# Value products of an attention kernel gathered in groups of four key tiles, with seven probability buffers and three weight slots

## The chip, the cores and the metric

The kernel runs on the 8 cores of one Trainium2 chip. Each core takes one of eight images and computes it whole; the cores exchange nothing. The metric is the device time in microseconds (us) of the slowest core. In the texts, PE is TensorE, DVE is VectorE, ACT is ScalarE, POOL is GpSimd, SP is SyncE, PSUM is the memory into which PE writes (8 banks, each 128 x 512 f32), and the other engines read it from there.

## The reference

Two attention layers, one after the other, on an input x of 8 images with 512 channels and 1024 positions. Per layer and image:

```
h   = group_norm(x, 32 groups) * gamma + beta
q,k,v = h @ Wqkv + bias                # 8 heads of 64 channels
p   = softmax(q k / 8) over the keys   # 1024 x 1024 per head
o   = p v
x   = x + o @ Wo + bo
```

The second layer has the columns of Wqkv in another order; the host sorts them, so that the kernel treats both layers alike.

## The kernel before

**Number format.** Projections and scores are made of pairs of fp32r numbers, a high part and a low part, so one product is three matmuls (helper `three`, line 934) or, for the scores, two (lines 1083 and 1088). The probabilities and v are plain f32; for one matmul the trace shows two records there.

**Stages of a layer.** `start` normalizes h in four channel tiles (kt 0 to 3), and PE accumulates the projections of pair 0 (q, k; in the second layer v of two tiles too) in six banks while the tiles of h arrive. `mixed` then makes the rest of v and the first maxima. Then come the 8 heads. After the last head the output projection (`out_part`) runs, while DVE already forms the statistics of the next layer.

**One head** has 8 steps j, one for each tile of 128 keys. In step j PE makes the scores of both halves of the 1024 queries (`scores`, lines 1083 and 1088, into three score banks in turn), ACT takes exp of each into a probability buffer (line 649), and PE multiplies the probabilities with v (`values`, line 1098: two matmuls of 64 columns each that run side by side). POOL, and DVE for tile 1 (for all in the last head), add up the probabilities for the denominators (lines 530 and 836).

**The order of PE's work is written out by hand.** `EVEN_STEPS`, `ODD_STEPS` and `LAST_STEPS` (lines 126 to 128) say for each step which other work stands in four places: before the scores of half 0, between the two scores, behind the scores, and at the end, behind the value products. M is one product of half a tile for the maximum of the next head (line 996; DVE reduces it in line 714), so MM is one tile; Q and K are projections of the next pair of heads (line 934; 12 matmuls each item; ACT makes two high parts, line 579, and two copies, lines 587 and 589, DVE two low parts, line 706); D is the denominator product (line 1014); R turns the maxima of a half into a row (line 1002), and waits for `mcol` (line 722), which DVE makes behind the last maximum of that half. These items take three work banks in turn. Before PE writes a bank, `claim` waits until the bank's former item has been drained by its engine.

The value products stand where `VALUES_AT` puts them: behind the scores of the odd steps, for the two tiles that lie two and one steps back. Step 1 of a head thus does the last tile of the head before and its own tile 0.

**Other orders by hand.** DVE adds tile 1 of an even head ahead of the fourth maximum of step 1 (`ADD_AT`), makes the reciprocals of the former head's denominators in steps given by `RECIP_AT` (line 843), and normalizes the former head behind the maxima of step 5 in even heads and step 4 in odd ones (`NORMALIZE_AT`, line 857). ACT takes Q and K items of a step behind its two exp. An exp that reuses a probability buffer waits until the value product and the sum of its former tile are made (lines 641 to 647).

**Weights.** Sixteen chunks of 512 KB (8 per layer: QK0, WV0, WV1, QK1, QK2, QK3, WO0, WO1) are loaded by SP into two stages, and split by ACT (high part, line 554) and POOL (low part, line 492) into four slots; chunk c takes slot c mod 4, so its split waits until chunk c-4 has been used. `SPLIT_AT` gives the steps; WV1 of the second layer is split at the layer boundary, behind the use of WO0.

**The start of the second layer.** POOL goes through `POOL_START[1]` in order: splits, the rstd of each channel tile (line 498), and the low parts of h (line 504) for tiles 0 to 2. DVE makes the low parts that POOL does not (`DVE_LOWS`, line 776), all of them behind the gain and shift of tile 3 (lines 758 and 761, which wait for POOL's rstd of tile 3). ACT makes the high parts and the whole h tile by tile (lines 567 and 571). PE waits for the low part of each half tile ahead of its k product.

Of the kernel before, what the change touches and what calls it, by code (L numbers as in the profile page):

```python
# [27 lines left out]
JT = T // P  # L28
# [17 lines left out]
QK0, WV0, WV1, QK1, QK2, QK3, WO0, WO1 = range(8)  # L46
CHUNKS = 8
QK_CHUNK = [QK0, QK1, QK2, QK3]
SLOTS, STAGES = 4, 2
PROBS = 5  # L50


STACK = [0, 2, 0, 1, 0, 2, 0, 1]
# [12 lines left out]
def max_pair(head, tile):  # L66
    return [("max", head, tile * HALVES + n) for n in range(HALVES)]
# [16 lines left out]
def mixed(layer):  # L84

    items = []
    for word in MIX[layer].split():
        kind, n = word[0], int(word[1])
        if kind == "v":
            items.append((("v", n, 0), OUT_BANKS[1 - n % 2]))  # L90
        elif kind == "m":
            items.extend(zip(max_pair(0, n), MIX_BANKS[n]))
        else:

            first = HALVES * layer * HEADS * JT
            items.append((("mrow", 0, n), SCORE_BANKS[(first + 1 + n) % 3]))
    return items
# [16 lines left out]
def act_start(layer):  # L114
    return start_order(ACT_START[layer])
# [15 lines left out]
def head_slots():  # L131
    heads = []
    for h in range(HEADS):
# [4 lines left out]
        for step in LAST_STEPS if h == LAST else ODD_STEPS if h % 2 else EVEN_STEPS:  # L138
# [31 lines left out]
POOL_START = [  # L170
    [("rstd", 0, 0), ("w", QK0, 0), ("low", 0, 0), ("rstd", 1, 0), ("w", QK0, 1), ("low", 0, 1), ("low", 1, 1), ("rstd", 2, 0),
     ("low", 1, 0), ("low", 2, 0), ("low", 2, 1), ("rstd", 3, 0), ("w", WV0, 0), ("w", WV0, 1), ("w", WV1, 0), ("w", WV1, 1)],
    [("w", CHUNKS + WV1, 0), ("rstd", 0, 0), ("w", CHUNKS + WV1, 1), ("low", 0, 0), ("rstd", 1, 0), ("low", 0, 1), ("low", 1, 0),
     ("rstd", 2, 0), ("low", 1, 1), ("low", 2, 0), ("rstd", 3, 0), ("low", 2, 1)]]
POOL_LOWS = [[(kt, n) for what, kt, n in order if what == "low"] for order in POOL_START]
DVE_LOWS = [[(kt, n) for kt in range(KT) for n in range(HALVES) if (kt, n) not in lows] for lows in POOL_LOWS]

# [8 lines left out]

VALUES_AT = [[], [2, 1]] * (JT // 2)


SPLIT_AT = {(0, 3): QK1, (1, 3): QK2, (3, 3): QK3, (4, 2): WO0, (5, 3): WO1,
            (6, 5): CHUNKS + QK0, (7, 3): CHUNKS + WV0}

O_HIGH_AT = {(2, JT - 1): 0, (4, JT - 1): 1, (LAST, 0): 2}
O_LOW_AT = {(2, JT - 1): 0, (4, JT - 1): 1, (LAST, 3): 2}
# [30 lines left out]
def of(order, *kinds):  # L227
    return [i for i in order if i[0] in kinds]
# [40 lines left out]
def build(nc, x, weights, params, y):  # L269
    ctx = ExitStack()  # L270

    def sb(name, shape, dt=F32):
        return ctx.enter_context(nc.sbuf_tensor(name, shape, dt))
# [4 lines left out]
    with ctx:  # L278
# [13 lines left out]

        probs = [sb(f"probs{i}", [P, T]) for i in range(PROBS)]
        sum_dve = sb("sum_dve", [P, T])
# [19 lines left out]
        rstd = sb("rstd", [P, KT])  # L314
# [85 lines left out]
        def steps(layer, h, j):  # L400

            return (layer * HEADS + h) * JT + j + 1

        def probs_of(layer, h, j):
            return probs[(steps(layer, h, j) - 1) % PROBS]

# [137 lines left out]
        def _(act):  # L544
            sc = nc.scalar

            def w_high(chunk, n):
                stage, slot = chunk % STAGES, chunk % SLOTS
                if n == 0:

                    act.wait_ge(w_loaded[stage], 16 * (chunk // STAGES + 1))
                    if chunk >= SLOTS:
                        act.wait_ge(*chunk_used(chunk - SLOTS))
                sc.copy(w_hi[:, slot, half_of(n)], w_stage[stage][:, half_of(n)]).then_inc(w_hi_made, 1)  # L554

            def whole_w_high(chunk):
                for n in range(HALVES):
                    w_high(chunk, n)

            def normalize_h(layer, kt):  # L560

                act.wait_ge(shifts_made, layer * KT + kt + 1)
                if layer > 0 and kt >= 2:
                    act.wait_ge(outs_filled, layer * len(OUT_ITEMS))
                for n in range(HALVES):
                    affine = dict(bias=shift[:, kt:kt + 1], scale=gain[:, kt:kt + 1])
                    sc.activation(h_hi[:, kt, half_of(n)], x_res[:, kt, half_of(n)], ACT.Identity,  # L567
                                  **affine).then_inc(h_hi_made, 1)
                    if layer > 0:

                        sc.activation(probs[kt][:, half_of(n)], x_res[:, kt, half_of(n)], ACT.Identity,
                                      **affine).then_inc(h_whole_made, 1)
# [42 lines left out]
            def start(layer):  # L615
                if layer == 0:
                    whole_w_high(QK0)
                    act.wait_ge(par_loaded, 16)
                for kt in range(KT):
                    normalize_h(layer, kt)  # L620
                    if layer == 0 and kt in (1, 2):
                        whole_w_high(WV0 if kt == 1 else WV1)
                places = SUMMED_BANK | dict(mixed(layer))
                for kind, a, n in act_start(layer):
                    if kind == "hi":
                        filled(layer, a)
                        qk_high(layer, a, n, bank[places[a]])
                    elif kind == "copy":
                        qk_copy(layer, a, n)
                    else:  # L630
                        take(layer, (kind, a, n), bank[places[kind, a, n]])
# [7 lines left out]
            def exp(layer, h, j, n):  # L639
                g = HALVES * (steps(layer, h, j) - 1) + n  # L640
                before = steps(layer, h, j) - PROBS
                if n == 0 and before > 0:
# [19 lines left out]
            for layer in range(LAYERS):  # L662
                start(layer)
                turn = 0
                for h in range(HEADS):
                    for j in range(JT):
                        before, between, behind, end = SLOTS_OF[h][j]
                        place = {}
                        for item in before + between + behind + end:
                            place[item] = bank[WORK_BANKS[turn % 3]]  # L670
                            turn += 1
                        early = before + between + of(behind, "mrow")
                        for item in early:
                            if for_act(item):
                                take(layer, item, place[item])
                        exp(layer, h, j, 0)
                        if (h, j) != (0, 0):
                            beside(layer, *divmod(h * JT + j - 1, JT), 1)
                        exp(layer, h, j, 1)
                        for item in behind + end:  # L680
                            if for_act(item) and item not in early:
                                take(layer, item, place[item])
                        beside(layer, h, j, 0)
                beside(layer, LAST, JT - 1, 1)
                for n in range(HALVES):
                    o_high(layer, PAIRS - 1, n)
                if layer + 1 < LAYERS:
                    whole_w_high((layer + 1) * CHUNKS + WV1)

        @block.vector  # L690
        def _(dve):
# [227 lines left out]
        def _(pe):  # L919
# [204 lines left out]
            for layer in range(LAYERS):  # L1124
                start(layer)
                turn = 0
                for h in range(HEADS):
                    for j in range(JT):
# [11 lines left out]
                        for item, place in behind:  # L1140
                            fill(layer, item, place)
                        for back in VALUES_AT[j]:
                            if j >= back:
# [75 lines left out]
```

## Time and profile before

| | |
|---|---|
| median of 3 runs | 559.01 us (558.93 to 559.11) |
| span of the profiled execution, slowest core (core 1) | 557.5 us |
| spans of the eight cores in it | 554.4 to 557.5 us |
| mean granted TensorE clock of the two dies | 0.996 and 0.995 |
| DVE, ACT, POOL busy | 388.2, 300.0 and 261.3 us |
| PE busy | 535.8 us |

The profile gives a span, from the first instruction to the last; the execution's own time isn't recorded beside it, and the median of the runs stands 1.5 us above that span. Times in rows are us from the span's start, and ns where said. A busy PE overlaps its matmuls, so the distance from one start to the next tells what a matmul costs, not its duration. A bracket at a row's end is the idle time of the engine before it, and what ended it; waits that fit under PE's overlapping matmuls have none.

### The profile page before, as it was taken

What the parts mean: (1) busy time and instruction counts of PE and PEld (TensorE: products, weight loads), DVE (VectorE), ACT (ScalarE), POOL (GpSimd) and SP (SyncE); (2) the same over time, 40 slices, a digit from 0 to 9 for tenths busy, and PEclk for the clock granted to TensorE, in tenths of its full rate; (3) what the DMA queues carried; (4) which work ended last, traced back from release to release, by engine and by line L of the source; (5) the groups of instructions that cost most, each with busy time, mean ns of one, the idle gap of its engine ahead of it and who ended that gap; (6) DMA issues with size and microseconds to landing.
All of it is one profiled execution on the core that took longest, in us unless ns stands there. A gap on an engine that the chain in (4) does not pass through costs nothing.

```text
span 557.5 us, 6536 instructions; the slowest of 8 cores (554.4 to 557.5 us)
## 1 busy us (share of the span) xinstructions
PE 535.8 (96%) x2320; PEld 304.3 (55%) x2320; DVE 388.2 (70%) x567; ACT 300.0 (54%) x517; POOL 261.3 (47%) x148
## 2 busy tenths in 40 slices
PE   1889999999999999999999999999999999999997
PEld 1667647444744464444678764744474446444465
DVE  5755773876687768759785767387768776875773
ACT  2335557645855585465136835764586558545510
POOL 5630083658176908483044007465817690847000
PEclk9989999999999999999999999999999999999999
DMA  7120010100010100031010001010001000000004
GB/s 225 41 77 0 1 38 0 58 1 19 0 59 1 56 1 19 1 92 40 2 38 1 0 1 38 1 58 1 19 1 56 1 20 1 19 1 20 0 0 152
DMA packets 8960, 16.18 MB, mean 29 GB/s; under 512 B 2144, under 2 KB 5216, under 8 KB 8928
## 3 DMA queue, kind: packets, MB, share of 16 engines
q1 hardware_dynamic: 8640, 15.47, 9.5%
q8 instruction: 19, 0.31, 0.2%
q10 hardware_dynamic: 288, 0.29, 0.1%
q14 instruction: 13, 0.11, 0.1%
HBM read 10.51 MB, written 2.10 MB: 23 GB/s over the span
## 4 chain that ended last, share of the span: by engine, by line
PE 92%; DVE 3%; DMA 2%; POOL 1%; issue 1%; ACT 1%; SPq 0%; POOLq 0%
PE bank L934 30%; PE bank L1098 21%; PE bank L1083 15%; PE bank L1088 11%; PE bank L996 10%; PE bank L1002 2%; DMA w_stage<-weights 2%; PE bank L1014 1%; DVE gain L758 1%; POOL h_lo L504 1%; DVE mx L714 1%; DVE shift L761 1%; ACT h_hi L567 0%; POOL rstd L498 0%; PE bank L1022 0%
## 5 line engine op out<-in xcount | busy, mean ns | idle before, releaser
L714 DVE TENSOR_REDUCE mx<-bank 128x1 f32<-128x512 f32 x256 | 164.4, 683 | 66.7 <-PE bank L996 65.5
L649 ACT ACTIVATE probs<-bank 128x512 f32<-128x512 f32 x256 | 143.4, 597 | 99.8 <-PE bank L1088 98.7
L530 POOL TENSOR_TENSOR sum_pool<-sum_pool,probs 128x1024 f32<-128x1024 f32 x68 | 161.4, 2374 | 8.1 <-ACT probs L649 3.7
L1098 PE MATMUL bank<-probs,v_sb 128*64 128x512 f32 x512 | 124.4, 605 | 0.0
L530 POOL TENSOR_TENSOR sum_pool<-sum_dve,probs 128x1024 f32<-128x1024 f32 x14 | 33.1, 2366 | 192.3 <-ACT probs L649 176.0
L1083 PE MATMUL bank<-q_hh,k_lh 128*128 128x512 f32 x256 | 115.5, 451 | 0.0
L1088 PE MATMUL bank<-q_lm,k_h 65*128 65x512 f32 x256 | 101.8, 398 | 0.0
L1083 PEld LDWEIGHTS bank<-q_hh,k_lh 128*128 128x128 f32 x256 | 48.1, 188 | 57.4 <-issue 30.1
L934 PE MATMUL bank<-h_hi,w_hi 128*128 128x512 f32 x160 | 66.0, 413 | 2.3 <-DVE h_lo L776 2.3
L934 PE MATMUL bank<-h_hi,w_lo 128*128 128x512 f32 x160 | 64.7, 405 | 0.0
L934 PE MATMUL bank<-h_lo,w_hi 128*128 128x512 f32 x160 | 64.4, 402 | 0.0
L996 PE MATMUL bank<-k_h,q_hh 64*128 64x512 f32 x136 | 63.5, 484 | 0.0
L1098 PEld LDWEIGHTS bank<-probs,v_sb 128*64 128x64 f32 x512 | 30.8, 136 | 53.4 <-issue 30.0
L492 POOL TENSOR_TENSOR w_lo<-w_stage,w_hi 128x512 fp32r<-128x512 f32 x32 | 43.6, 1377 | 34.5 <-ACT w_hi L554 34.5
L996 PE MATMUL bank<-k_lh,q_hh 64*128 64x512 f32 x120 | 58.2, 493 | 0.0
L1088 PEld LDWEIGHTS bank<-q_lm,k_h 65*128 65x128 f32 x256 | 48.6, 190 | 5.6 <-issue 0.4
L996 PEld LDWEIGHTS bank<-k_h,q_hh 64*128 64x128 f32 x136 | 23.9, 183 | 48.4 <-DVE mx L714 26.8
L706 DVE SCALAR_TENSOR_TENSOR q_lm<-bank,par,q_hh 64x512 fp32r<-64x512 f32 x32 | 23.8, 748 | 28.7 <-ACT q_hh L579 28.2
L934 PEld LDWEIGHTS bank<-h_hi,w_hi 128*128 128x128 f32 x160 | 31.4, 196 | 9.3 <-DVE h_lo L776 2.7
L934 PEld LDWEIGHTS bank<-h_lo,w_hi 128*128 128x128 f32 x160 | 31.4, 196 | 7.1
L934 PEld LDWEIGHTS bank<-h_hi,w_lo 128*128 128x128 f32 x160 | 31.5, 197 | 6.4
L607 ACT ACTIVATE q_lm<-bank 1x512 fp32r<-1x512 f32 x32 | 18.7, 586 | 29.0 <-PE bank L1002 28.8
(74 smaller groups left out, 619.7 us busy)
## 6 DMA issues: line engine op xcount, KB each, us to landing
w_stage<-weights SPq DMA_DIRECT2D x16, 512.0 KB, 4.1
recips<-dens SPq DMA_DIRECT2D x96, 32.0 KB, 1.9
y<-x_res SPq DMA_DIRECT2D x8, 256.0 KB, 3.0
x_res<-x SPq DMA_DIRECT2D x3, 512.0 KB, 10.8
x_res<-x ACTq DMA_DIRECT2D x1, 256.0 KB, 3.6
x_res<-x SPq DMA_DIRECT2D x1, 256.0 KB, 3.4
par<-params ACTq DMA_DIRECT2D x1, 28.0 KB, 7.7
```

Of the source, the lines that this page charges most:

```text
L492: gp.tensor_tensor(w_lo[:, slot, half_of(n)], w_stage[chunk % STAGES][:, half_of(n)], w_hi[:, slot, half_of(n)].bitcast(F32), ALU.subtract ...
L530: gp.tensor_tensor(sum_pool[:, :], (sum_dve if first else sum_pool)[:, :], probs_of(layer, h, tile)[:, :], ALU.add).then_inc(adds_pool, 1)
L607: sc.activation(q_lm[STACK[a]][D:D + 1, half_of(n)], ps[0:1, :], ACT.Copy, scale=-1.0).then_inc(act_drained, 1)
L649: sc.activation(probs_of(layer, h, j)[:, half_of(n)], bank[SCORE_BANKS[g % 3]][:, :], ACT.Exp, scale=SCALE).then_inc(exps_done, 1)
L706: v.scalar_tensor_tensor(out=out, in0=ps[rows, :], scalar=bias, in1=hi.bitcast(F32), op0=ALU.add, op1=ALU.subtract).then_inc(dve_drained, 1)
L714: v.reduce_max(mx[:, t, n:n + 1], ps[:, :], axis=AX.X).then_inc(dve_drained, 1)
L934: done = mm(out, a, b, start=(first and i == 0), stop=(last and i == 2))
L996: mm(out[:, :], q_hh[s][rows, t * P:(t + 1) * P], keys[:, half_of(half)], start=True, stop=True).then_inc(filled_dve, 1)
L1002: done = mm(out[0:1, t * P:(t + 1) * P], mcol[:, n * 4 + t:n * 4 + t + 1], ident_r[:, :], start=True, stop=True)
L1083: mm(out, k_lh[s][:, keys], q_hh[s][:, half], start=True, stop=False)
L1088: mm(out, k_h1[s][:, keys], q_lm[s][:, half], start=False, stop=True).then_inc(scores_made, 1)
L1098: done = mm(o_ps[h % 2][rows_of(half), :], v_sb[:, j, h * D:(h + 1) * D], probs_of(layer, h, j)[:, half_of(half)], start=(j == 0), stop=(j ...
```

## The change

`VALUES_AT` puts the value products behind the scores of steps 3 and 7 alone, for the four tiles that lie four to one steps back. The probability buffers go from five to seven, the weight slots from four to three, so that chunk c waits for the use of chunk c-3. With three slots WV0 of the second layer can be split only once WO0 has been used: its split leaves step 3 of the last head and takes the place that WV1's had at the layer boundary (ACT behind the last o_high, POOL first in its start order). The split of WV1 moves into the start of the second layer: on ACT behind the normalization of channel tile 2, on POOL behind the low part of tile 1, its first half ahead of the rstd of tile 3. The low parts of channel tile 2 leave POOL for DVE. The orders of the other items in the steps stay as they are.

```
@@ line 49
-SLOTS, STAGES = 4, 2
-PROBS = 5
+SLOTS, STAGES = 3, 2
+PROBS = 7
@@ POOL_START[1], line 173
-    [("w", CHUNKS + WV1, 0), ("rstd", 0, 0), ("w", CHUNKS + WV1, 1), ("low", 0, 0), ("rstd", 1, 0), ("low", 0, 1), ("low", 1, 0),
-     ("rstd", 2, 0), ("low", 1, 1), ("low", 2, 0), ("rstd", 3, 0), ("low", 2, 1)]]
+    [("w", CHUNKS + WV0, 0), ("rstd", 0, 0), ("w", CHUNKS + WV0, 1), ("low", 0, 0), ("rstd", 1, 0), ("low", 0, 1), ("low", 1, 0),
+     ("rstd", 2, 0), ("low", 1, 1), ("w", CHUNKS + WV1, 0), ("rstd", 3, 0), ("w", CHUNKS + WV1, 1)]]
@@ line 189
-VALUES_AT = [[], [2, 1]] * (JT // 2)
+VALUES_AT = [[], [], [], [4, 3, 2, 1]] * (JT // 4)
@@ SPLIT_AT, line 193
-            (6, 5): CHUNKS + QK0, (7, 3): CHUNKS + WV0}
+            (6, 5): CHUNKS + QK0}
@@ ACT, start, line 620
                     if layer == 0 and kt in (1, 2):
                         whole_w_high(WV0 if kt == 1 else WV1)
+                    elif layer > 0 and kt == 2:
+                        whole_w_high(layer * CHUNKS + WV1)
@@ ACT, end of a layer, line 688
-                    whole_w_high((layer + 1) * CHUNKS + WV1)
+                    whole_w_high((layer + 1) * CHUNKS + WV0)
```

## Rows read from the trace of the kernel before

**Rows 1.** The page: the chain that ended last, its shares by engine.

```profile
PE 92%; DVE 3%; DMA 2%; POOL 1%; issue 1%; ACT 1%; SPq 0%; POOLq 0%
```

**Rows 2.** Timeline of PE, head 0, layer 0, step 1: start us, us, engine, line.

```profile
68.50 1.08 PE L1098 MATMUL bank<-probs,v_sb 128*64 128x512 f32 x4
69.51 0.50 PE L1083 MATMUL bank<-q_hh,k_lh 128*128 128x512 f32 x1
```

**Rows 3.** Timeline of PE, head 3 (odd), layer 0, steps 1 to 3.

```profile
152.48 1.94 PE L1098 MATMUL bank<-probs,v_sb 128*64 128x512 f32 x8
154.35 0.50 PE L1083 MATMUL bank<-q_hh,k_lh 128*128 128x512 f32 x1
...
156.70 0.40 PE L1083 MATMUL bank<-q_hh,k_lh 128*128 128x512 f32 x1
```

**Rows 4.** Timeline of ACT, the same stretch of head 3.

```profile
155.20 1.08 ACT L649 ACTIVATE probs<-bank 128x512 f32<-128x512 f32 x2
156.17 0.62 ACT L554 CAST w_hi<-w_stage 128x512 fp32r<-128x512 f32 x1
```

**Rows 5.** Timeline of PE, then of DVE, head 3, steps 5 and 6.

```profile
163.14 1.94 PE L1098 MATMUL bank<-probs,v_sb 128*64 128x512 f32 x8
...
166.77 0.50 PE L1083 MATMUL bank<-q_hh,k_lh 128*128 128x512 f32 x1
...
163.01 0.65 DVE L722 TENSOR_TENSOR mcol<-mx 128x4 fp32r<-128x4 f32 x1
163.58 1.40 DVE L857 TENSOR_TENSOR o_nat<-bank,recips 64x512 f32<-64x512 f32 x2
165.01 2.68 DVE L714 TENSOR_REDUCE mx<-bank 128x1 f32<-128x512 f32 x4
```

**Rows 6.** Timeline of PE, then of DVE, head 4 (even), steps 1 and 2.

```profile
175.22 1.94 PE L1098 MATMUL bank<-probs,v_sb 128*64 128x512 f32 x8
...
178.75 0.50 PE L1083 MATMUL bank<-q_hh,k_lh 128*128 128x512 f32 x1
...
175.93 1.22 DVE L836 TENSOR_TENSOR sum_dve<-probs 128x1024 f32<-128x1024 f32 x1
177.06 0.68 DVE L714 TENSOR_REDUCE mx<-bank 128x1 f32<-128x512 f32 x1
```

**Rows 7.** Timeline of PE, then of DVE, head 4, step 5.

```profile
185.97 1.94 PE L1098 MATMUL bank<-probs,v_sb 128*64 128x512 f32 x8
187.84 0.50 PE L996 MATMUL bank<-k_h,q_hh 64*128 64x512 f32 x1
...
185.29 1.82 DVE L714 TENSOR_REDUCE mx<-bank 128x1 f32<-128x512 f32 x3
```

**Rows 8.** Timeline of PE, then of ACT, last head, layer 0, steps 1 to 3.

```profile
253.29 1.08 PE L1098 MATMUL bank<-probs,v_sb 128*64 128x512 f32 x4
...
250.62 0.60 ACT L649 ACTIVATE probs<-bank 128x512 f32<-128x512 f32 x1
```

**Rows 9.** Timelines of ACT, POOL, DVE and PE, start of the second layer.

```profile
299.08 0.80 ACT L571 ACTIVATE probs<-x_res,shift,gain 128x512 f32<-128x512 f32 x1
...
299.86 0.56 POOL L498 TENSOR_TENSOR rstd<-veps,minus_half 128x1 f32<-128x1 f32 x1
...
300.45 1.24 DVE L758 TENSOR_TENSOR gain<-rstd,par 128x1 f32<-128x1 f32 x1 [2.52 <-POOL rstd L498]
301.72 0.22 DVE L761 SCALAR_TENSOR_TENSOR shift<-gmean,gain,par 128x1 f32<-128x1 f32 x1
303.60 0.69 DVE L776 TENSOR_TENSOR h_lo<-probs,h_hi 128x512 fp32r<-128x512 f32 x1 [1.66 <-ACT probs L571]
...
300.46 0.39 PE L934 MATMUL bank<-h_hi,w_hi 128*128 128x512 f32 x1
```

**Rows 10.** The page: groups of instructions by line (busy us, mean ns).

```profile
L492 POOL TENSOR_TENSOR w_lo<-w_stage,w_hi 128x512 fp32r<-128x512 f32 x32 | 43.6, 1377 | 34.5 <-ACT w_hi L554 34.5
```

**Rows 11.** Window 30 to 40: busy PE, PEld, DVE, ACT, POOL; clock; DMA share, GB/s.

```profile
30.00:40.00 10.00, 7.73 (x27) 5.91 (x26) 5.74 (x7) 4.08 (x6) 2.84 (x3) 0.83 0.32 107
```

## The prediction

> **What bounds the kernel now.** I read the chain that ended last first, then the timelines of PE, and of the engine that PE's next bank or operand comes from, around each value group that moves. The chain is 92% PE [rows 1], so PE's own order sets the time: work that leaves PE is gained, and a wait that appears in its stream is lost, unless other PE work stands there. The reader is to see that the value groups are that other work. A group is 1.87 us in which PE needs neither a work bank nor a score bank, and in several places the engines behind PE use just this time to catch up.
>
> **What grouping saves.** The group of one tile in the first head takes from 68.50 to 69.51, 1.01 us [rows 2]; a group of two from 152.48 to 154.35, 1.87 us [rows 3]. One tile more is 0.86, so opening a group costs 0.15. A group of four is then 0.15 + 4 x 0.86 = 3.59 us. Each head has four groups before and two after, so 16 heads open 32 fewer: 32 x 0.15 = 4.8 us saved, with nothing lost if no wait appears. In each head I now shift PE's stream in before's clock: a removed group takes 1.87 away less the wait that it uncovers, and a doubled group adds 3.59 - 1.87 = 1.72.
>
> **Odd heads (1, 3, 5), step 1.** The removed group follows the two K projections at 152.48. Their end also starts ACT's last high parts and copies, which don't move; only then comes exp of step 2, at 155.20, two exps in 1.08 us, so the first is done at about 155.8 [rows 4]. The last score of step 3 is the fourth after the projections, and its bank (three in turn) is the one that this exp frees. It starts at 156.70 now [rows 3]; without the group it would be ready at 154.83 and starts at about 155.86. The shift is -0.84 instead of -1.87: 1.03 us are uncovered.
>
> **Odd heads, step 5.** The removed group starts at 163.14. Behind it stands an R item that needs `mcol`, which DVE makes from 163.01 for 0.65, then it normalizes for 1.40, and only from 165.01 does it reduce the two banks of step 5, four maxima in a row in 2.68 [rows 5]. Without the group R waits until 163.7, the scores of step 6 follow, and the two M items behind them take the banks of step 5: the second is free at 165.01 + 2 x 0.67, some 166.35. PE is at the next score at 166.77, where it is now [rows 5]. DVE had exactly filled the group's time. The shift is 0.
>
> An odd head comes to -0.84 + 1.72 + 0 + 1.72 = +2.60; six of them, +15.6 us. The repeat is the same in heads 1 and 5 and in the second layer, so one stretch stands for six.
>
> **Even heads 2, 4, 6, step 1.** Ahead of the fourth maximum of step 1 DVE adds tile 1, 175.93 for 1.22; the maximum itself runs from 177.06 to 177.74 [rows 6]. The D item and two M items of step 2 follow the group; with D as seventh item of the head, the second M takes the fourth maximum's bank. With the group gone PE gets there at about 176.45 (it is 1.87 ahead of 178.31, the start of both M items, 0.44 before the score at 178.75), waits until 177.8 and starts the next score at 178.22 instead of 178.75 [rows 6]: shift -0.53, 1.34 us uncovered. In head 0 there is no D, the banks fall otherwise, and the maximum needed is an earlier one: nothing to speak of is uncovered.
>
> **Even heads, step 5.** Behind the group, which starts at 185.97, stand two M items. Their banks come from three maxima that DVE reduces from 185.29 to 187.11; the second M needs the second of them, done at 186.5 [rows 7]. So the M pair ends its start at 186.6 instead of 187.84 [rows 7]: shift -1.24, 0.63 uncovered. Without DVE's reciprocals (head 0) it is about 0.1.
>
> An even head comes to -0.53 + 1.72 - 1.24 + 1.72 = +1.67; six, +10.0. In the first head of a layer the first group has one tile only, and by the same steps it comes to (-1.01 + 0.19) + 0.86 + (-1.87 + 0.13) + 1.72, about 0.
>
> **Last heads.** ACT puts two o_high between its exps, so the last exp of step 1 ends at 251.22 [rows 8]; without the group the first score of step 3 waits for the bank of this exp, the second for the next exp's, some 0.5 later (two exps in 1.08 [rows 4]); one score on, at about 252.35, the value products can start, which is 253.29 now [rows 8]: shift -0.94. In the second half almost all is gained: -0.94 + 1.72 - 1.87 + 1.72 = +0.6, less some 0.2 for scores that now follow on scores. Two of them, +0.8.
>
> **Layer boundary.** The split of WV0 takes WV1's place and is done long before PE asks; the loads have their stage free early, on SP's queue too; with the freed split in the last head POOL and ACT only have less to do. Costed at nothing, covered by work of several us. WV1's split is different. ACT's last normalization of tile 2 ends at 299.88 [rows 9]; the high part, 0.62 [rows 4], fits into ACT's idle time, until 300.5. POOL then makes the low half, 1.38 on average [rows 10], to 301.9, and the rstd of tile 3 is queued behind it: it ends at 302.4, not 300.42 [rows 9]. The gain of tile 3 takes 1.24, the shift 0.22 [rows 9]: 303.95. Only behind these does DVE make the low part of tile 2, 0.69 like that of tile 3 now [rows 9], to 304.65. PE needs it for the k product at 300.46 [rows 9]. Wait: 4.2 us. Tile 3's own part is ready by the time PE has done tile 2 (six items, some 4 us), so this is paid once. Seven probability buffers in place of five give exp and the sums more room, and cost nothing; every reuse still lies three steps behind its value product, as now.
>
> **The clock.** In the window from 30 to 40 us PE is busy 7.73 us, and the granted clock is 0.83 [rows 11]: after PE's idle time, about 2.3 us in one piece, a stretch ran at the lower level, 1.2 instead of 2.4 GHz, and 10 x 0.17 = 1.7 us were lost. The idle time at the boundary is longer, so I take 1.7 us more; 0 would be the other end. The Trainium skill says the same in "TensorE: Matmul & The Clock Gate", section "Why this matters for your kernels": idle gaps between bursts of matmuls let the clock fall. By this rule the term stands; the waits of a microsecond within the heads would not bring it.
>
> **Sum.** 15.6 + 10.0 + 0.8 + 4.2 + 1.7 = 32.3 us over the profiled span of 557.5 us, so a span of 589.8; the median of the runs, 559.01, stands 1.5 above the span, and the forecast is 591 us.
>
> **Rivals.**
> (a) The uncovered waits are smaller. For: waits that fit under overlapping matmuls carry no idle time in the profile, so places where DVE seems to hold PE may have some tenths of slack, and the sharpest case, step 5 of odd heads, rests on a queue in which DVE's normalization could come out elsewhere. Against: the stretch repeats alike. If that place gave back its 1.87 us in six heads, the time would be 591 - 11 = 580 us.
> (b) The other side: faster. Grouping saves 4.8 us; if the waits above don't appear, because a doubled group lets DVE and ACT get so far ahead that the next three steps run on stock, and the boundary alone costs its 4.2 without clock loss, the time is 559 - 4.8 + 4.2 = 558.4; with that wait hidden too, 554 us. It decides at the work banks: PE can hold only three items undrained, so stock beyond three can't exist, and this speaks against it. The Trainium skill has the rule for this side, in "TensorEngine Tiling (Array Packing)", section "Key Properties": a change of tiling mode drains TensorE. Row and rule agree on the 0.15; by the rule alone the 32 changes fewer give a gain.
> (c) More: a wait delays the next item for DVE, that one the next R item, and the short even heads also meet the reciprocals' transfers late. One more wait of 0.6 us in twelve heads gives 591 + 7 = 598 us, and the boundary could pass its delay to the first maxima of the second layer.
>
> **Chances.** As forecast, 585 to 597: 0.65. Rival (a), 570 to 585: 0.18. Rival (c), over 597: 0.09. Rival (b), faster by over 0.2% (a measurement of this kernel can tell that much from no change): 0.05; within 0.2%: 0.03. So faster 0.05, same 0.03, slower 0.92. The range goes from 577, which takes in most of (a), to 598.
>
> **What would show it.** In the changed kernel: value groups of about 3.6 us; PE idle ended by DVE's `mx` behind steps 1 and 5 of even heads and by `mcol` and `mx` in step 6 of odd heads; a score of step 3 in odd heads that starts right behind the exp of step 2; heads 1, 3 and 5 some 2.6 us longer than now, 2, 4 and 6 some 1.7, head 0 unchanged; one idle time of about 4 us at the start of the second layer, ended by DVE's `h_lo`, and a lower clock behind it. Heads that get shorter would make the forecast wrong; so would a boundary without that gap.

## The result and the profile after

The changed kernel takes 650.74 us (four runs, 649.37 to 650.88) beside 559.05 us of the kernel before on the same chip: 1.163 times as long, 95% interval 1.162 to 1.165. Any of these kernels also has slower executions, in which the cores of one die show a lower granted clock than the others; ratios and comparisons below leave them out. Forecast were 591.0, range 577 to 598. The direction is right; the forecast is 60 us too low, and the measured time lies far outside the range. From here a head is counted from its first exp to the first exp of the next, "half clock" is 1.2 instead of 2.4 GHz.

The head of the page of the changed kernel, its line of the granted clock, and its chain that ended last (92% PE before, [rows 1]):

```profile
span 648.9 us, 6535 instructions; the slowest of 8 cores (644.3 to 648.9 us)
...
PEclk9989999779867986899997999867997889787999
...
PE 75%; DVE 13%; issue 4%; ACT 4%; POOL 2%; DMA 1%; ACTq 0%; POOLq 0%; DVEq 0%
```

DVE now holds 13% of the chain instead of 3%, so waits for it have appeared. But the clock's line says more: it had a digit under 9 only in the third slice before, and now has them all along. The mean granted clock is 0.90 on every core, before 0.99 to 1.00. A lost tenth of 649 us is some 65 us.

The windows of two heads (us; then busy PE, PEld, DVE, ACT, POOL with instructions; granted clock; DMA share; GB/s). Before, head 3 and head 4 of the first layer:

```profile
139.50:172.90 33.40, 33.40 (x148) 18.81 (x146) 24.89 (x35) 22.11 (x38) 17.79 (x9) 1.00 0.08 25
172.90:193.90 21.00, 20.90 (x96) 9.33 (x95) 15.66 (x23) 12.06 (x23) 16.46 (x9) 1.00 0.13 36
```

The changed kernel, the same heads:

```profile
153.70:195.40 41.70, 38.90 (x148) 21.01 (x146) 24.95 (x35) 22.14 (x38) 16.56 (x8) 0.84 0.06 20
195.40:221.90 26.50, 24.76 (x96) 10.71 (x95) 17.71 (x23) 12.18 (x22) 17.52 (x8) 0.87 0.10 30
```

The same 148 and 96 matmuls; PE is idle 2.8 and 1.7 us where it was idle 0 and 0.1, and busy 5.5 and 3.9 us longer for the same work. The wait is the smaller part; the slower work is the larger. Cut into pieces of 2 us, head 3 shows where (the changed kernel, same columns):

```profile
165.70:167.70 2.00, 2.00 (x10) 1.39 (x9) 1.97 (x3) 1.83 (x4) 0.00 (x0) 1.00 0.00 0
167.70:169.70 2.00, 1.25 (x4) 0.44 (x4) 1.94 (x3) 1.95 (x4) 0.00 (x0) 1.00 0.06 16
169.70:171.70 2.00, 1.74 (x6) 0.78 (x8) 1.71 (x4) 2.00 (x5) 1.13 (x1) 0.78 0.18 49
171.70:173.70 2.00, 2.00 (x6) 0.47 (x4) 0.88 (x2) 0.71 (x2) 2.00 (x2) 0.50 0.22 57
...
179.70:181.70 2.00, 0.62 (x7) 0.43 (x5) 2.00 (x2) 0.52 (x2) 1.92 (x2) 0.84 0.00 0
181.70:183.70 2.00, 1.59 (x5) 0.71 (x3) 1.94 (x4) 1.19 (x2) 1.87 (x1) 0.50 0.00 0
183.70:185.70 2.00, 2.00 (x4) 0.78 (x3) 1.39 (x3) 0.00 (x0) 0.00 (x0) 0.50 0.02 4
...
191.70:193.70 2.00, 2.00 (x12) 0.42 (x6) 0.00 (x0) 0.00 (x0) 0.00 (x0) 1.00 0.00 0
```

Twice a gap in PE's work, and twice, from about its end on, a granted clock of 0.50 although PE is busy again: for 3.4 us at the first gap, for 10.2 us at the second. The timeline of PE at these gaps, heads 3 and 4 (start, us, engine, line, what; in brackets the idle time before it and who ended it; lines from L622 on are 2 higher than before):

```profile
169.96 0.50 PE L1085 MATMUL bank<-q_hh,k_lh 128*128 128x512 f32 x1 [1.01 <-ACT probs L651]
...
181.31 0.58 PE L1004 MATMUL bank<-ident_r,mcol 128*1 128x128 f32 x4 [1.38 <-DVE mcol L724]
...
183.25 0.79 PE L998 MATMUL bank<-k_h,q_hh 64*128 64x512 f32 x1 [0.41 <-DVE mx L716]
...
200.29 0.50 PE L998 MATMUL bank<-k_lh,q_hh 64*128 64x512 f32 x1 [0.85 <-DVE mx L716]
...
217.15 0.40 PE L1004 MATMUL bank<-ident_r,mcol 128*1 128x128 f32 x4 [0.80 <-DVE mcol L724]
217.48 3.65 PE L1100 MATMUL bank<-probs,v_sb 128*64 128x512 f32 x16
221.06 0.50 PE L1085 MATMUL bank<-q_hh,k_lh 128*128 128x512 f32 x1
```

These are the waits forecast, at the places forecast and near their size: behind the exp in step 3 of an odd head 1.01 (forecast 1.03), in its step 6 1.38 + 0.41 (1.87), in an even head 0.85 (1.34) and 0.80 (0.63, though by another release: `mcol`, not `mx`). A value group of four takes 217.48 to 221.06, 3.58 (forecast 3.59). Not every wait is followed by half clock: no even head shows any behind the 0.80. At half clock the first matmul behind the gap lasts 0.79 where the same form takes 0.50.

**The ledger**, from the two profiled executions (557.5 to 648.9 us, +91.4). "Half clock" is half of the time spent at 0.50, which is the most that it can have cost, since in part of it PE would have waited anyway.

| part | grew by | half clock at most | left | forecast without clock |
|---|---|---|---|---|
| six odd heads | 49.2 | 39.3 | 9.9 | 15.6 |
| six even heads | 33.3 | 20.5 | 12.8 | 10.0 |
| last heads and boundary | 7.5 | 3.4 | 4.1 | 5.0 |
| first heads, start | 1.3 | 0 | 1.3 | 0 |
| sum | 91.3 | 63.2 | 28.1 | 30.6 |

At the boundary (the changed kernel's timelines of POOL, DVE and PE) the rstd stands behind the weight half, and what follows stands behind the rstd, as forecast; PE is idle 3.92 us (forecast 4.2):

```profile
342.32 1.26 POOL L492 TENSOR_TENSOR w_lo<-w_stage,w_hi 128x512 fp32r<-128x512 f32 x1 [3.83 <-ACT w_hi L554]
343.54 0.55 POOL L498 TENSOR_TENSOR rstd<-veps,minus_half 128x1 f32<-128x1 f32 x1
...
344.12 1.21 DVE L760 TENSOR_TENSOR gain<-rstd,par 128x1 f32<-128x1 f32 x1 [4.35 <-POOL rstd L498]
345.50 1.29 DVE L778 TENSOR_TENSOR h_lo<-probs,h_hi 128x512 fp32r<-128x512 f32 x2
...
346.33 0.77 PE L936 MATMUL bank<-h_hi,w_hi 128*128 128x512 f32 x1 [3.92 <-DVE h_lo L778]
```

### The profile page after: what moved, and what is told of

Same layout as the page of the kernel before. It is cut to its first block, busy times and chain, and to the rows that moved or that the text cites. A ratio compares the mean times of both kernels' runs of the same rounds, so it can differ in the third digit from the quotient of the medians.

```text
span 648.9 us, 6535 instructions; the slowest of 8 cores (644.3 to 648.9 us)
## 1 busy us (share of the span) xinstructions
PE 594.0 (92%) x2320; PEld 328.7 (51%) x2320; DVE 402.6 (62%) x569; ACT 301.1 (46%) x517; POOL 256.1 (39%) x146
## 4 chain that ended last, share of the span: by engine, by line
PE 75%; DVE 13%; issue 4%; ACT 4%; POOL 2%; DMA 1%; ACTq 0%; POOLq 0%; DVEq 0%
PE bank L936 25%; PE bank L1100 22%; PE bank L1085 10%; PE bank L998 9%; PE bank L1090 7%; DVE mx L716 5%; DVE mcol L724 2%; ACT k_h L579 1%; DVE gain L760 1%; DVE o_nat L859 1%; DVE sum_dve L838 1%; ACT probs L651 1%; PE bank L1004 1%; DMA x_res<-x 1%; DVE dens L845 1%
## 5 line engine op out<-in xcount | busy, mean ns | idle before, releaser
L1100 PE MATMUL bank<-probs,v_sb 128*64 128x512 f32 x512 | 144.2, 714 | 0.0
L1085 PE MATMUL bank<-q_hh,k_lh 128*128 128x512 f32 x256 | 123.7, 483 | 7.6 <-ACT probs L651 7.6
L1090 PE MATMUL bank<-q_lm,k_h 65*128 65x512 f32 x256 | 110.1, 430 | 0.0
L1085 PEld LDWEIGHTS bank<-q_hh,k_lh 128*128 128x128 f32 x256 | 51.7, 202 | 63.6 <-issue 31.9
L1100 PEld LDWEIGHTS bank<-probs,v_sb 128*64 128x64 f32 x512 | 40.3, 165 | 85.2 <-issue 72.9
L998 PE MATMUL bank<-k_h,q_hh 64*128 64x512 f32 x136 | 71.5, 543 | 2.4 <-DVE mx L716 2.4
L998 PE MATMUL bank<-k_lh,q_hh 64*128 64x512 f32 x120 | 66.1, 559 | 5.7 <-DVE mx L716 5.1
L492 POOL TENSOR_TENSOR w_lo<-w_stage,w_hi 128x512 fp32r<-128x512 f32 x32 | 42.0, 1330 | 48.1 <-ACT w_hi L554 48.1
L1090 PEld LDWEIGHTS bank<-q_lm,k_h 65*128 65x128 f32 x256 | 52.9, 207 | 5.8 <-issue 0.4
L998 PEld LDWEIGHTS bank<-k_h,q_hh 64*128 64x128 f32 x136 | 26.5, 202 | 54.7 <-DVE mx L716 27.4
```

The lines of the kernel that those rows point to most:

```text
L492: gp.tensor_tensor(w_lo[:, slot, half_of(n)], w_stage[chunk % STAGES][:, half_of(n)], w_hi[:, slot, half_of(n)].bitcast(F32), ALU.subtract ...
L998: mm(out[:, :], q_hh[s][rows, t * P:(t + 1) * P], keys[:, half_of(half)], start=True, stop=True).then_inc(filled_dve, 1)
L1085: mm(out, k_lh[s][:, keys], q_hh[s][:, half], start=True, stop=False)
L1090: mm(out, k_h1[s][:, keys], q_lm[s][:, half], start=False, stop=True).then_inc(scores_made, 1)
L1100: done = mm(o_ps[h % 2][rows_of(half), :], v_sb[:, j, h * D:(h + 1) * D], probs_of(layer, h, j)[:, half_of(half)], start=(j == 0), stop=(j ...
```

## The experiments

**Theory:** each uncovered wait costs itself, and often a stretch at half clock as well; the parts of the change add up. **Rivals:** (A) the long value groups lower the clock by themselves; (B) the weights or the seven buffers do it; (C) the waits alone cost the 91 us, the clock being a symptom. The runs split the change in two, then place by place, then take the waits away.

**1. The groups alone, in the kernel before.**

```diff
-VALUES_AT = [[], [2, 1]] * (JT // 2)
+VALUES_AT = [[], [], [], [4, 3, 2, 1]] * (JT // 4)
```

> The kernel before with one line changed: value products in groups of four at steps 3 and 7; five buffers, four slots and the old order of the weights stay. Theory (uncovered waits in the heads, and these waits bring the clock down): of the 91.7 us the heads hold all but some 8, so about 642 us (636 to 648), the granted clock again near 0.90, heads 1, 3, 5 some 8 us longer than before and 2, 4, 6 some 6. Rival (the clock falls because of the weights' part, whose idle time of 4 us starts it, or three slots delay the heads): the heads cost only their forecast 26 us, about 585 us, clock above 0.98.

Measured: 653.55 to 665.61 us in four executions, above the 636 to 648 expected. Its cores differ; two of them in the profile:

```profile
core 4: 663.7 us, clock 0.843
...
core 6: 640.0 us, clock 0.906
```

The cores lie far apart, so only core 6 is compared closely, whose clock is near that of the changed kernel (0.906 beside 0.900): there the heads are as in the changed kernel (odd 41.4 to 41.8, even 25.6 to 26.8 us), and its span is 82.5 us above the 557.5 of before. The heads' part of the ledger is 49.2 + 33.3, also 82.5. So the heads' loss needs neither the seven buffers nor the new order of the weights; the slower cores have long stretches at a granted clock of 0.81 besides (core 4: 105 us from 276.28 on), which core 6 has not.

**2. The rest of the change without the groups** (buffers, slots, weights): the changed kernel with `VALUES_AT` of before.

> The changed kernel with value products in groups of two as before; seven buffers, three slots, and the new order of the weights stay. Theory: one idle time of about 4 us at the start of the second layer and a stretch at half clock behind it (6.8 us of it cost 3.4), so 559 + 7.5 = 566.5 us (564 to 569), every head as long as before. Rival: the weights' part is what starts the low clock in the heads: over 600 us.

Measured: 566.52 us, ratio 1.012 (1.009 to 1.014), with one idle time of 3.86 us at the boundary and 6.8 us at half clock from its last microsecond on; every head is as long as before. Rival (B) is out for the heads: this part is 7.5 of the 91 us, all at the boundary. Forecast for this part were 4.2 + 1.7 = 5.9.

**3. The groups with narrow maxima.** DVE reduces only 128 of 512 columns of each score bank, so the true maximum is left out and most of DVE's late releases fall away.

```diff
-v.reduce_max(mx[:, t, n:n + 1], ps[:, :], axis=AX.X).then_inc(dve_drained, 1)
+v.reduce_max(mx[:, t, n:n + 1], ps[:, 0:128], axis=AX.X).then_inc(dve_drained, 1)
```

> As e1_groups_alone, but every maximum of DVE is taken over the first 128 of its 512 columns (the shift in front of exp is left smaller than the true maximum; nothing else is left out), so that DVE drains a work bank in some 0.3 us instead of 0.68. Theory (DVE's waits and the clock that follows them): the waits in even heads and in step 6 of odd heads go, only ACT's wait of 1 us in step 3 of odd heads stays: 559 - 4.8 + 6 = about 560 us (553 to 572), clock above 0.97. Rival (long value groups of column tiles are themselves what lets the clock fall): clock still near 0.90 and over 600 us.

Measured: 596.42 us, and 611.64 in an execution in which one core ran 15 us longer than the rest; a miss: 553 to 572 were expected. The even heads came to 21.1 us at full clock, but in odd heads the wait for the exp stays. Two odd heads of this kernel, windows and PE at the exp's wait:

```profile
376.30:410.60 34.30, 33.00 (x148) 18.94 (x146) 16.78 (x33) 21.43 (x38) 19.03 (x9) 1.00 0.08 24
487.00:528.70 41.70, 39.02 (x148) 20.87 (x146) 21.48 (x35) 22.10 (x38) 18.14 (x9) 0.84 0.03 7
```

```profile
392.58 0.50 PE L1083 MATMUL bank<-q_hh,k_lh 128*128 128x512 f32 x1 [1.00 <-ACT probs L649]
...
503.31 0.50 PE L1083 MATMUL bank<-q_hh,k_lh 128*128 128x512 f32 x1 [1.00 <-ACT probs L649]
```

Both heads wait the same 1.00 us for the exp. One keeps full clock and takes 34.3 us; in the other the clock falls, further waits appear under it, and it takes 41.7. Four of six odd heads went the second way. So the size of a single wait does not decide it, and this is against (C): the same wait costs 1 us or 8.

**4. Pairs, with a wait put in.** The kernel before; DVE does a reciprocal of 128x512 on data that nobody reads, ahead of the first maximum of step 5 in heads 1, 3 and 5.

```diff
...
+if h % 2 and h < LAST and (j, n) == (5, 0):
...
+    v.reciprocal(idle_work[:, :], idle_work[:, :]).then_inc(idle_made, 1)
```

> The kernel before, groups of two, with one more reciprocal of 128x512 on DVE (about 3.4 us, on a tile of its own) ahead of the first maximum of step 5 in heads 1, 3 and 5. It puts a wait for DVE into PE's stream without touching the value groups. Theory (waits lower the clock, with groups of two as well): each of the six heads is longer by the wait, some 2 to 3.5 us, and by more than that, because half clock stretches appear: 559 + 6 x 5 to 8 = 590 to 607 us, clock under 0.98. Rival (only long groups lower it): 571 to 580 us with the clock at 0.99 or more.

Measured: 602.76 us, ratio 1.077 (1.074 to 1.080). The profile, an odd head and the even head behind it, and PE's wait in the odd one:

```profile
146.80:187.80 41.00, 37.80 (x148) 20.24 (x146) 29.14 (x36) 22.22 (x39) 18.19 (x9) 0.88 0.07 20
187.80:208.70 20.90, 20.80 (x96) 9.30 (x95) 15.58 (x23) 11.98 (x23) 15.89 (x8) 1.00 0.13 38
```

```profile
176.37 0.79 PE L1004 MATMUL bank<-k_h,q_hh 64*128 64x512 f32 x1 [3.20 <-DVE mx L716]
```

An idle time of 3.20 us, then 10.2 us at half clock, and the head is 7.6 us longer, more than twice its wait. All six odd heads are like it. With the old groups of two, this rules (A) out as a necessary cause; the wait is longer than those of the changed kernel's heads, though, so it does not show that theirs suffice with pairs.

**5 to 8. The moves one by one**, each in the kernel before:

```diff
-VALUES_AT = [[], [2, 1]] * (JT // 2)
+def values_at(h, j):
+    moved = FIRST_MOVED if j < JT // 2 else SECOND_MOVED
+    if h in moved:
+        return [4, 3, 2, 1] if j % 4 == 3 else []
+    return [2, 1] if j % 2 else []
```

with `FIRST_MOVED` = (1, 3, 5) in run 5, (2, 4, 6) in run 6, and `SECOND_MOVED` the same in runs 7 and 8.

> The kernel before with one kind of move alone: in heads 1, 3 and 5 the value group of step 1 goes to step 3 (four tiles there); all else in pairs. By the sum on record 0.88 us a head, 5.3 us in all, 564.5 us, from a wait of PE for exp of 1.03 us in step 3. Theory (even a wait of 1 us can let the clock fall, in some heads and not in others, as the same wait did with narrow maxima): PE idle of 1.0 us in all six heads, and 0 to 5 us more in each, 566 to 590 us, with heads that differ among one another. Rival (1 us is too short to matter, as the prediction had it): 563 to 566 us, clock 0.995.

> The kernel before, in heads 2, 4 and 6 the value group of step 1 goes to step 3. By the sum on record 1.19 us a head, 7.1 us in all: 566 us, from a wait of 1.34 us for DVE's maxima behind its sum of tile 1, of which some 0.85 us is idle time without any matmul. Theory: 566 us if the clock stays, up to 3.4 us more for each head where it falls; 566 to 580. Rival (waits for a work bank are hidden, the prediction's rival a): under 562.

> The kernel before, in heads 1, 3 and 5 the value group of step 5 goes to step 7. By the sum on record all of 1.72 us a head is lost: 10.3 us, 569.5 us. Theory: this place has two waits close together (R for mcol, the next M for its bank), so the clock falls here in most heads and costs 3 to 5 us in each: 580 to 600 us. Rival (a) of the prediction (DVE's queue gives the 1.87 us back): 559 us or less.

> The kernel before, in heads 2, 4 and 6 the value group of step 5 goes to step 7. By the sum on record 0.48 us a head: 562 us (561 to 564); the wait is 0.63 us and hardly idle, so no half clock: clock 0.995 or more. Rival (mcol and the R item behind it take up to 0.8 us more, as in the changed kernel, and let the clock fall): 565 to 580 us.

| run | moved | time, us | per head by my steps | per head where the clock stayed full | half clock |
|---|---|---|---|---|---|
| 5 | first half, odd | 599.38 (1.065 to 1.079) | +0.88 | +4.3 | in four of six odd heads |
| 6 | first half, even | 570.64 and 597.47 | +1.19 | +0.9 to 1.2 | in three of six, 3.4 us each |
| 7 | second half, odd | 591.83 (1.054 to 1.063) | +1.72 | +1.0 to 1.4 with half of the time at half clock taken off | in all six, 6.8 to 10.2 us |
| 8 | second half, even | 568.80 (1.011 to 1.023) | +0.48 | +0.5 to 1.7 | none |

(In brackets the interval of the ratio; "by my steps" is the prediction's shift plus 1.72.) Run 6 agrees with the steps where the clock stays; of its two executions the second had two cores at a mean clock of 0.92, and the profile of the first shows the erratic part again: an idle time of 0.85 us in each of heads 2, 4 and 6, and the clock falls in three of these six. Run 7 is near, and in the range expected. Runs 5 (566 to 590 expected) and 8 (561 to 564) are not, and for one reason, seen at the last odd head of run 5, which kept full clock (DVE, POOL, PE):

```profile
527.89 2.22 DVE L729 TENSOR_TENSOR mcol<-mx 128x4 fp32r<-128x4 f32 x1
...
525.30 4.79 POOL L537 TENSOR_TENSOR sum_pool<-sum_pool,probs 128x1024 f32<-128x1024 f32 x2 [2.22 <-ACT probs L656]
...
530.26 0.40 PE L1009 MATMUL bank<-ident_r,mcol 128*1 128x128 f32 x4 [1.86 <-DVE mcol L729]
```

`mcol` is a maximum over 128 by 4 numbers, and here it takes 2.22 us. It ends at 530.11; POOL's second add ends at 525.30 + 4.79 = 530.09. PE waits for it. This head's other `mcol`, at 518.54, lasts 2.13 us and puts DVE's maxima off, and PE waits another 1.04 us for one of them; with the 1.00 for the exp that is nearly all of the +4.3. It is the same in [rows 5]. The 0.65 that I took for DVE's work ended at 163.66; POOL in the kernel before had three adds in a row from 161.26, and the first of them ended at 163.63, 2.37 after its start:

```profile
161.26 7.26 POOL L530 TENSOR_TENSOR sum_pool<-sum_pool,probs 128x1024 f32<-128x1024 f32 x3
```

The four moves cost 40.2, 11.5, 32.6 and 9.6 us beside the 559.19 of before on their chip, 94 together, while all groups moved at once cost the heads 82.5. So the last part of the theory does not hold: the parts do not simply add, since one move shifts what the next one meets.

**9 and 10. `mcol` in another form**, in the changed kernel and in the one before. One source instead of two:

```diff
-v.tensor_tensor(mcol[:, tiles], mx[:, tiles, 0], mx[:, tiles, 1], ALU.max).then_inc(maxima_made, 1)
+v.reduce_max(mcol[:, tiles], mx[:, tiles, :], axis=AX.X).then_inc(maxima_made, 1)
```

> The changed kernel with one instruction of DVE in another form: mcol, the larger of the two half maxima, by a reduce over its one SBUF operand in place of a tensor_tensor of two. In the traces mcol lasts 0.17 us when POOL is idle and up to 2.2 us when an add of POOL runs, and ends with that add; R, and PE with it, waits for it. Theory (mcol blocked by POOL's add is the second thing that the forecast took too small): mcol 0.2 us throughout, no idle time of PE ended by mcol, 15 to 35 us less than the 650 us, 615 to 635 us. Rival (its length is DVE's own, or DVE's queue): mcol as long as before, 645 to 652 us.

> The kernel before with the same edit to mcol. Its waits at mcol are few (0.1 us in head 4, hidden elsewhere), so both theories give nearly the time of before: 558 to 559.1 us, at most 1 us gained; slower only if the reduce of 128x8 takes longer than 0.65 us, or frees DVE so that it meets POOL elsewhere.

Measured: 620.41 and 623.09 us (ratio 1.112, 1.109 to 1.115), some 29 us less than the changed kernel; and 556.88 us in the kernel before (0.9955, 0.994 to 0.997), a gain of 0.45%. The second is more than the 1 us that was expected at most: odd heads are 0.3 us shorter, though the profile of the kernel before shows no idle time of PE there. All instances of `mcol`: least, median and longest in ns. Before, changed, run 9, run 10:

```profile
L722 DVE TENSOR_TENSOR mcol<-mx x32: 161/314/2282, 56.5 to 509.2; 128x4 fp32r<-128x4 f32 x32
```

```profile
L724 DVE TENSOR_TENSOR mcol<-mx x32: 161/1056/2132, 57.0 to 597.6; 128x4 fp32r<-128x4 f32 x32
```

```profile
L724 DVE TENSOR_REDUCE mcol<-mx x32: 161/161/163, 53.0 to 568.0; 128x4 fp32r<-128x8 f32 x32
```

```profile
L722 DVE TENSOR_REDUCE mcol<-mx x32: 160/161/164, 56.8 to 507.1; 128x4 fp32r<-128x8 f32 x32
```

The form with two sources takes up to 2.3 us and the other always 0.16, beside the same POOL work: in the changed kernel 24 of the 32 instances ran beside a POOL instruction, and each of them ended about 0.02 us after it; in run 9 again 24 ran beside one, and none was held. No idle time of PE over 0.1 us is ended by `mcol` in run 9 any more, and the mean clock is 0.94 instead of 0.90. All twelve heads still have half clock, together 75 us of it instead of 120, so that up to 22 us of the gain are the clock's; with half of it taken off, an odd head is 1.8 to 2.0 us longer than before, an even one 1.2 to 1.6. The Trainium skill has the rule in "SBUF — State Buffer", section "Who interferes with whom": a DVE instruction with two SBUF inputs contends with a GpSimd instruction that reads SBUF, over a port pair that is locked and not shared out, while a reduction on trn2 never contends. The trace agrees on both points, with the 2.22 and the end at 530.1, and with the 0.16 above.

**11. The weights repaired**: run 2 with tile 2's low parts, made by POOL again, and the rstd of tile 3 ahead of both halves of WV1 in POOL's order.

```diff
-     ("rstd", 2, 0), ("low", 1, 1), ("w", CHUNKS + WV1, 0), ("rstd", 3, 0), ("w", CHUNKS + WV1, 1)]]
+     ("rstd", 2, 0), ("low", 1, 1), ("low", 2, 0), ("rstd", 3, 0), ("low", 2, 1),
+     ("w", CHUNKS + WV1, 0), ("w", CHUNKS + WV1, 1)]]
```

> e2_weights_alone (pairs, seven buffers, three slots) with another order at the start of the second layer: POOL makes the low parts of channel tile 2 and the rstd of tile 3 where it did before, and both halves of WV1 after them. Theory (the idle time of 3.9 us came from rstd behind the split and the low parts behind the gain): it shrinks to the 1.3 us until the first half of WV1 is split, with 0 to 3.4 us for the clock: 560.3 to 564 us against 566.5. Rival (three slots or ACT's two extra high parts cost by themselves): 565 us or more.

Measured: 560.87 us, ratio 1.003 (1.002 to 1.004), no half clock at the boundary. What is left of the 3.86 us:

```profile
303.79 0.50 PE L937 MATMUL bank<-w_hi,h_hi 128*128 128x512 f32 x1 [0.98 <-POOL w_lo L493]
```

So it was mostly the order on POOL's queue that cost, as the prediction had it; the moved loads and buffers have at most what is left beside this wait: 0.3% of 559 us is 1.7, less the 0.98, so under 1 us.

**12. Only the last heads' second half merged**, in the kernel before (the one place where I had put nearly all of the gain of a merge).

> The kernel before, in the last head alone the value group of step 5 goes to step 7, where by the record nothing is uncovered. Theory (an opened group costs 0.15 us, and some 0.2 more where scores follow on scores): two heads x 0.15 to 0.35 = 0.3 to 0.7 us gained, 558.3 to 558.8, clock unchanged. Rival (a long group costs clock or time by itself): 559.1 or more.

Measured: 558.88 us, ratio 0.9990 (0.998 to 1.000): a few tenths, as expected.

**13. All long groups, and the waits taken away**: run 3 with the new `mcol`, and ACT makes the two copies of the second K item behind the first exp of step 2 and not ahead of it, so that this exp is early. The true maximum is left out as in run 3.

```diff
+exp(layer, h, j, 0)
+while put_off:
+    qk_copy(*put_off.pop(0))
```

> Groups of four (five buffers, four slots) with all three sources of waits taken away at once: maxima over 128 of 512 columns (the true maximum is left out), mcol by a reduce, and ACT makes the two copies of the second K item behind the first exp of step 2 instead of ahead of it. Theory (long groups cost nothing by themselves; PE's waits, and the half clock that follows them, are the whole loss): no idle time of PE over 0.5 us in the heads, no stretch at half clock there, and the gain of 0.15 us for each of 32 groups: 552 to 556.5 us. Rival (a group of four lets the clock fall by itself): half clock remains and the time is over 565 us.

Measured: 562.12 us, ratio 1.004 (1.003 to 1.006). Head 3, head 4, and the stretch around head 1:

```profile
140.90:174.30 33.40, 33.17 (x148) 19.13 (x146) 17.75 (x35) 22.13 (x39) 17.60 (x9) 1.00 0.09 25
174.30:195.40 21.10, 20.88 (x96) 9.71 (x95) 8.86 (x22) 12.11 (x23) 16.37 (x9) 1.00 0.13 38
...
100.00:125.00 25.00, 24.55 (x100) 10.55 (x101) 9.63 (x31) 12.31 (x23) 16.61 (x8) 0.93 0.11 32
```

The same groups of four, and a full clock in 15 of 16 heads; idle times within the heads are 0.37 us at most. So long groups by themselves don't bring the clock down as in the changed kernel: (A) is out as the cause of the loss. One stretch of 3.4 us at half clock remains, in head 1, on two of the eight cores; the only idle time of PE in that head is

```profile
100.80 0.49 PE L1003 MATMUL bank<-k_h,q_hh 64*128 64x512 f32 x1 [0.23 <-DVE k_lh L713]
```

So the clock can also fall where the head's only idle time is 0.23 us, and in this one place the groups of four are not cleared. The time itself missed (552 to 556.5 were expected): the 4.8 us of fewer groups do not show. The other odd heads have the length of before (33.4), heads 2, 4 and 6 are 0.2 to 0.4 us longer, the last ones, up to their last value product, 0.5 longer (two waits of 0.37 for the exp; the prediction had +0.4 there), the first ones 0.3 shorter, and 1.7 go to the stretch of half clock in head 1. Where the saved openings of groups went I can't say; part goes to waits of 0.22 us that remain in each head between the first and the last.

**14. The two small gains together**: the kernel before with the new `mcol` and run 12's merge.

> A candidate: the kernel before with mcol by a reduce and, in the last head, the value group of step 5 in step 7. Both gains add if they have nothing to do with one another: 556.9 - 0.3 = 556.6 us (556.0 to 557.0).

Measured: 556.43 us, ratio 0.9943 (0.993 to 0.996), the fastest of all.

## Why the prediction was wrong

**The clock, the step that failed.** It stood as "the waits of a microsecond within the heads would not bring it", and priced half clock at 1.7 us, at the boundary alone. I had one row for it, a gap of 2.3 us [rows 11], and took the shorter ones to be harmless without a row. In the changed kernel every one of the twelve heads has half clock, behind idle times of 0.85 us in the even heads, and of 1.01 (in five of six) and 1.4 to 2.1 us in the odd ones: at most 59.8 us there, and 3.4 at the boundary. That the waits bring it rests on run 13, where the waits and nearly all of the half clock go together while the groups of four stay, and on run 4, where a wait put in brings it with groups of two. The Trainium skill, in "TensorE: Matmul & The Clock Gate", section "Why this matters for your kernels", warns of idle gaps between bursts of matmuls, longer ones than those in these heads; the boundary (3.92 idle, then 0.50) agrees with it, and the heads show that the fall also comes after much shorter ones (0.85, 1.01 and 1.38 us, above). The measurement decides. With the term right the sum would have been 30.6 + 63 and so near the 91; the range had no case for it, and rival (c), the one for more, added only further waits.

**Direction and rival (b).** PE's own order sets the time, and the groups were cover: both hold. Heads did not get shorter. The group of four has the length forecast (3.58 instead of twice 1.87, so 0.16 per opening); run 13, with most waits gone, did not get this back in its time. The Trainium skill's rule for (b), in "TensorEngine Tiling (Array Packing)", section "Key Properties", that a change of tiling mode drains TensorE, agrees with the 0.16; that the drain is what costs it, no run here shows.

**Odd heads, step 1 (1.03 uncovered).** Right in place and size (1.01, by the exp). **Odd heads, step 5 (shift 0).** Right in size: 1.79 idle. But its inner working was wrong, and the size was in part luck: the wait for `mcol` was 1.38 where some 0.6 was forecast, and the one for the bank 0.41 where the rest was. The 0.65 for `mcol` is no duration of DVE's, it is the rest of POOL's add, and it changes with every shift of PE against POOL. Hence +4.3 instead of +0.88 in run 5, where the first half moves and the second stays. All six odd heads together left 9.9 where 15.6 were forecast, with the most that half clock can have cost taken off.

**Even heads.** Step 1: 0.85 idle for 1.34; run 6 gives +0.9 to 1.2 per head against 1.19. Step 5: 0.63 by `mx` was forecast, 0.80 by `mcol` came; run 8 gives up to +1.7 against 0.48. The six heads left 12.8 where 10.0 were forecast. In both kinds of head the second mis-sized term is the price of `mcol`: run 9 takes it out of the changed kernel and gains some 29 us, waits and clock together.

**Head 0** grew by 0.4 (forecast 0), the **last heads and the boundary** by 4.1 without half clock (5.0). The **boundary's wait**, 3.92 for 4.2, came by the chain forecast: POOL's half, rstd, gain, h_lo. Its clock term was 3.4 instead of 1.7. Buffers and loads, costed at nothing, come to under 1 us (run 11).

**What stays open.** Why the clock falls after a wait in one head and not after the same wait in another (run 3, 1.00 us; run 8 waits up to 1.36 us for `mcol` and keeps full clock). How much of the 63.2 us would have been waits at full clock: it is an upper bound, and the two compound, since in run 3 PE idled 1.3 us in the odd head at full clock and 2.7 us in the one whose clock fell. Whether waits as short as those in the changed kernel's heads bring the clock down with groups of two as well: such waits stood only in kernels with groups of four (runs 1, 3 and 5 to 9), the wait put in with pairs was 3.20 us, and the 0.98 us at the boundary of run 11, with pairs, brought no fall. And where the 4.8 us of run 13 are.

## What to carry to other kernels

Work that needs neither a bank nor an operand of another engine is cover: before moving it, list which engine catches up under it, and price the wait that is left bare twice, once as itself and once with a stretch at half clock behind it (here it was the second price that counted, 63 beside 28 us). When a fully busy PE takes longer for the same number of matmuls, read the granted clock of that window before looking for a bound. A tiny instruction whose duration varies from 0.16 to 2.3 us is waiting for something: see what ends when it ends, and price it from its fastest instance plus that.

## What the runs showed of the hardware that I had not expected

- TensorE's granted clock went to 0.50 after idle times of about a microsecond among otherwise dense matmuls, and stayed there 3.4, 6.8 or 10.2 us although PE was busy again; after the same 1.00 us it fell in one head and not in another (run 3).
- A 128x4 maximum with two sources in SBUF lasts until the POOL instruction beside it ends, up to 2.28 us in the kernel before; as a reduction it takes 0.16 us in all 32 instances. This alone made the kernel before 0.45% faster.
